# Graph layer set-up: later P products, W1a in halves, a third raw weight buffer and another order of loads

### What does this kernel compute?

```python
h = relu(layernorm(x))                       # x: 1250 x 512
# first graph layer, 20000 edges (dst sorted)
ef  = concat([h[src], h[dst], edge_attr])    # W1 = W1a over W1b over W1c
m   = mish(mish(ef @ W1 + b1) @ W2 + b2)
agg = segment_sum(m, dst)
u   = mish(concat([h, agg]) @ W3 + b3)       # W3 = W3a over W3b
x   = x + layernorm(h + u @ W4 + b4) * gamma0 + beta0
# second graph layer
h   = relu(layernorm(x))
y   = h @ Ws.T + segment_mean(h[src], dst) @ Wn.T + bias
out = x + layernorm(y) * gamma1 + beta1
```

### Which lines change?

It moves P products, gives W1b a raw buffer of its own, loads and splits W1a in two halves, and changes the order of loads, of the splits of W3b and W4, and of the first gathers. The groups' turned rows get a fourth place (in memory that group 3 and 4 of P's result use later).

```diff
-P_EARLY = 2
-P_BANK = [6, 6, 6, 2, 4]
+P_EARLY = 1
+P_BANK = [6, 2, 6, 2, 4]
+HT = [0, 3, 2, 0, 1]
+W_RAW = [0, 1, 2, 1, 0, 1, 0, 1]
...
+        late_keep_at = top[0] + (NG - 2) * 4 * GW * 4
+        w_raw.append(nc.alloc_sbuf_tensor_at("w_raw2", [P, C, D], F32, offset=late_keep_at))
...
 # SyncE
-            load_w(0)
+            for h in range(2):
+                sp.dma_start(w_raw[0][:, 2 * h:2 * h + 2, :],
+                             w["W1a"][2 * h * P:2 * (h + 1) * P, :].rearrange("(c p) n -> p c n", p=P)
+                             ).then_inc(s_w1a[h], 16)
             load_w(1)
+            load_w(2)
+            h_out(0, True)
             for c in range(C):
                 sp.dma_start(b3col[:, c:c + 1], v["b3"][0, c * P:(c + 1) * P].rearrange("(p a) -> p a", a=1)
...
-            load_w(2)
             load_w(3)
-            h_out(0, True)
-
+            h_out(1, True)
             sp.wait_ge(s_ix, 5)
             sp.dma_start(base_d.rearrange("o (a b) -> (o a) b", b=1), dr_base[:]).then_inc(s_based, 16)
             sp.dma_start(max_d.rearrange("o (a b) -> (o a) b", b=1), dr_top[:]).then_inc(s_based, 16)
+            tables_out(0, 0)
             sp.wait_ge(s_based, 32)
             sp.dma_start(base_b[:], base_d.partition_broadcast(P)).then_inc(s_basein, 16)
             sp.dma_start(max_row[:], max_d).then_inc(s_basein, 16)
-            tables_out(0, 2)
-            load_w(4)
-            load_w(5)
             tables_out(1, 2)
...
-            with sp.Fori(2, NG - 2) as g:
-                tables_out(g, 2)
-            tables_out(NG - 2, 1)
+            tables_out(2, 2)
+            load_w(4)
+            load_w(5)
+            tables_out(3, 1)
             tables_out(NG - 1, 0)
 # GpSimd
             gather_a(0, 0)
-            gather_a(0, 1)
+            gather_a(0, 1, rows=(0,))
             gather_b(0, 0)
+            gather_a(0, 1, rows=(1,))
             gather_b(0, 1)
-            pool.wait_ge(s_pps, NG - 1)
-            pool.memset(agg_row[:, 2 * C * GW:], 0.0).then_inc(s_zero, 1)
-            pool.wait_ge(s_pps, NG)
-            pool.memset(agg_row[:, 0:2 * C * GW], 0.0).then_inc(s_zero, 1)
...
+            pool.wait_ge(s_pre1, 1)
+            gather_a(0, 2)
+            pool.wait_ge(s_pps, NG - 2)
+            pool.memset(agg_row[:, 2 * C * GW:], 0.0).then_inc(s_zero, 1)
+            gather_b(0, 2)
+            pool.wait_ge(s_pre1, 2)
+            gather_a(0, 3)
+            ends_of(0, 4)
+            pool.wait_ge(s_pps, NG)
+            pool.memset(agg_row[:, 0:2 * C * GW], 0.0).then_inc(s_zero, 1)
+            gather_b(0, 3)
+            step(0, 4)
+            step(0, 5)
 # ScalarE
-            for g in range(P_EARLY, NG):
+            for g in range(P_EARLY, NG - 1):
                 p_out(g)
...
             step(0, -1, second=False)
+            p_out(NG - 1)
             step(0, 0, second=False)
 # VectorE, first products
-            split_w(0)
+            w1a_high(0)
             hT_parts(0, 0)
-            low_w(0)
+            w1a_low(0)
+            w1a_high(1)
+            w1a_low(1)
+            hT_parts(0, 1)
             split_w(1)
-            hT_parts(0, 1)
             low_w(1)
             split_w(2)
             low_w(2)
 # VectorE, first edges
+                for j in range(2):
+                    dve.wait_ge(s_gb[0][j], 16)
+                split_w(4)
+                low_w(4)
                 cap1(0, 0)
...
+                split_w(5)
+                low_w(5)
+                tail1(0, 0)
+                h1_high(0, 0, first=True)
...
-                tail1(0, 0)
-                h1_high(0, 0, first=True)
...
-            for k in (4, 5):
-                split_w(k)
-                low_w(k)
 # TensorE
             def nodes0(g, ahead, behind):
-                split_done(pe, "W1a")
                 a_product(g, 0)
+                if not behind:
+                    a_product(g, 1)
                 if g < P_EARLY:
                     p_product(g)
                 split_done(pe, "W1b")
                 b_product(g, 0)
                 if ahead:
                     h_turned(g + 1)
-                a_product(g, 1)
+                if behind:
+                    a_product(g, 1)
                 b_product(g, 1)
...
-            for g in range(P_EARLY, NG):
+            for g in range(P_EARLY, NG - 1):
                 p_product(g)
...
                 adj(0, 0, first=True)
                 z1(0, 0, first=True)
+                p_product(NG - 1)
                 adj(0, 1)
                 z1(0, 1)
```

More of the change, by code:

```diff
@@ L230, in build @@
                                                  offset=agg_at + (2 * k + 1) * C * GW * 4))
+        hT_hi.append(nc.alloc_sbuf_tensor_at("hT_hi3", [P, C, GW], F32R, offset=late_keep_at))
+        hT_lo.append(nc.alloc_sbuf_tensor_at("hT_lo3", [P, C, GW], F32R, offset=late_keep_at + C * GW * 4))
         psum = ctx.enter_context(nc.psum_tensor("psum", [P, 8, D], F32))
@@ L241, in build @@
         s_vec4 = sem("last_vectors_in")
-        s_wraw = [sem(f"w_raw_in{i}") for i in range(2)]
+        s_wraw = [sem(f"w_raw_in{i}") for i in range(3)]
+        s_w1a = [sem(f"w1a_half_in{h}") for h in range(2)]
         s_xin = [sem(f"x_in{j}") for j in range(2)]
@@ L264, in build @@
         s_wlo_dve = sem("first_w_lo_ready")
+        s_w1ahi = sem("w1a_halves_hi_ready")
+        s_w1alo = sem("w1a_halves_lo_ready")
         s_ix = sem("index_steps")
@@ L367, in split_done @@
             k = W_ORDER.index(k) if isinstance(k, str) else k
-            if k == BY_POOL:
+            if k == 0:
+                eng.wait_ge(s_w1alo, 2)
+            elif k == BY_POOL:
                 eng.wait_ge(s_wlo, 1)
             else:
-                eng.wait_ge(s_wlo_dve, k + 1 if k < BY_POOL else k)
+                eng.wait_ge(s_wlo_dve, k if k < BY_POOL else k - 1)
         def apart(eng):
@@ L387, in load_w @@
             def load_w(k):
[L389 to L392, removed]
+                if k >= 3:
+                    split_done(sp, max(i for i in range(k) if W_RAW[i] == W_RAW[k]))
+                sp.dma_start(w_raw[W_RAW[k]][:], w[W_ORDER[k]].rearrange("(c p) n -> p c n", p=P)
+                             ).then_inc(s_wraw[W_RAW[k]], 16)
             def load_ea(m, c):
@@ L404, in _, with h_out @@
             sp.dma_start(id_h[:], ident_h).then_inc(s_idh, 16)
-            load_w(0)
+            for h in range(2):
+                sp.dma_start(w_raw[0][:, 2 * h:2 * h + 2, :],
+                             w["W1a"][2 * h * P:2 * (h + 1) * P, :].rearrange("(c p) n -> p c n", p=P)
+                             ).then_inc(s_w1a[h], 16)
             load_w(1)
+            load_w(2)
+            def h_out(g, more):
+                for j in range(2):
+                    n = 2 * g + j
+                    sp.wait_ge(s_h, n + 1)
+                    sp.dma_start(tab_h[bass.ds(n * P, P), :], hout[j][:]).then_inc(s_tabh[j], 16)
+                    if more:
+                        sp.dma_start(xin[j][:], x[bass.ds((n + 2) * P, P), :]).then_inc(s_xin[j], 16)
+            h_out(0, True)
             for c in range(C):
@@ L551, in split_w @@
                 slot = W_SLOT[W_ORDER[k]]
-                pool.wait_ge(s_whi, k + 1)
-                pool.tensor_tensor(w_lo[slot][:], w_raw[k % 2][:], w_hi[slot][:].bitcast(F32),
+                pool.wait_ge(s_whi, k)
+                pool.tensor_tensor(w_lo[slot][:], w_raw[W_RAW[k]][:], w_hi[slot][:].bitcast(F32),
                                    ALU.subtract).then_inc(s_wlo, 1)
@@ L562, in ends_of, with gather_a @@
                 pool.tensor_copy(idx_ab[c // 2 % 2][:], ends_i[:, bass.ds(4 * k + c, 2), :]).then_inc(s_idx, 1)
-            def gather_a(k, c):
+            def gather_a(k, c, rows=(0, 1)):
                 q = c % 2
@@ L568, in gather_a @@
                 apart(pool)
-                for j in range(2):
+                for j in rows:
                     pool.indirect_dma_start(
@@ L601, in _ @@
             gather_a(0, 0)
-            gather_a(0, 1)
+            gather_a(0, 1, rows=(0,))
             gather_b(0, 0)
+            gather_a(0, 1, rows=(1,))
             gather_b(0, 1)
-            agg_row = aggT[:].rearrange("p c e -> p (c e)")
-            pool.wait_ge(s_pps, NG - 1)
-            pool.memset(agg_row[:, 2 * C * GW:], 0.0).then_inc(s_zero, 1)
-            pool.wait_ge(s_pps, NG)
-            pool.memset(agg_row[:, 0:2 * C * GW], 0.0).then_inc(s_zero, 1)
             def step(k, c):
@@ L620, in step @@
                 gather_b(k, c)
-            with pool.Fori(0, (PAIRS - 3) // 4) as k:
+            agg_row = aggT[:].rearrange("p c e -> p (c e)")
+            pool.wait_ge(s_pre1, 1)
[11 more added lines that the diff above has]
+            step(0, 5)
+            with pool.Fori(1, (PAIRS - 3) // 4) as k:
                 for c in range(2, 6):
@@ L681, in nodes0 @@
                     h_rows(g + 1)
+                early = not behind or not ahead
                 a_out(g, 0)
```

(64 more changed lines are left out.)

### Where does the old version spend its time?

The page is one execution under the profiler, slowest core; times in us unless marked ns, Lnnn a source line. Parts: engine busy times, 40 slices in busy tenths (PEclk is TensorE's granted clock), DMA queues, the critical chain, the costliest instruction groups (busy, mean ns, idle before and its releaser), DMA issues. The chain is left out here.

```text
span 1077.1 us, 19166 instructions
## 1 busy us (share of the span) xinstructions
PE 1027.1 (95%) x6042; PEld 899.0 (83%) x6042; DVE 905.5 (84%) x1648; ACT 735.7 (68%) x818; POOL 527.1 (49%) x396
## 2 busy tenths in 40 slices
PE   5999699999999999999999999999999977999997
PEld 4779588888888888888888888888888866887785
DVE  5445399999999999999999999999999978776365
ACT  1321398888888888888888888888888844443221
POOL 0304766666666666666666666666665220311110
PEclk9999899999999999999999999999999988999999
DMA  8463566666656666666666666566667552211043
GB/s 279 171 213 103 115 139 135 138 129 130 134 129 130 135 131 134 128 134 132 128 139 130 128 136 131 130 132 138 129 129 192 129 122 79 73 60 56 16 140 105
DMA packets 83551, 138.92 MB, mean 129 GB/s; under 512 B 25074, under 2 KB 36034, under 8 KB 83522
## 3 DMA queue, kind: packets, MB, share of 16 engines
q0 software_dynamic: 35392, 88.04, 40.0%
q1 hardware_dynamic: 48130, 50.51, 15.0%
HBM read 122.84 MB, written 15.66 MB: 129 GB/s over the span
## 5 line engine op out<-in xcount | busy, mean ns | idle before, releaser
L581 POOL DMA_INDIRECT ga<-tab_b,idx_ab x158 | 257.6, 1631 | 149.6 <-DMA ga<-tab_a,idx_ab 121.1
L570 POOL DMA_INDIRECT ga<-tab_a,idx_ab x158 | 206.6, 1307 | 134.7 <-PE psum L1494 89.8
L1511 PE MATMUL psum<-w_hi,h_hi 128*128 128x512 f32 x632 | 254.6, 403 | 0.0
L1511 PE MATMUL psum<-w_lo,h_hi 128*128 128x512 f32 x632 | 247.7, 392 | 0.0
L1532 PEld LDWEIGHTS psum<-onehot,r 128*128 128x128 f32 x1264 | 153.0, 191 | 6.0
L1516 PE MATMUL psum<-w_hi,h_lo 128*128 128x512 f32 x632 | 156.3, 389 | 0.7 <-DVE h_lo L993 0.7
L699 ACT ACTIVATE r<-psum 128x1024 f32<-128x1024 f32 x79 | 81.3, 1029 | 104.7 <-PE psum L1494 104.7
L1532 PE MATMUL psum<-onehot,r 128*128 128x48 f32 x1264 | 148.4, 270 | 0.0
L1516 PEld LDWEIGHTS psum<-w_hi,h_lo 128*128 128x128 f32 x632 | 118.5, 188 | 25.9 <-DVE h_lo L993 1.4
L1511 PEld LDWEIGHTS psum<-w_hi,h_hi 128*128 128x128 f32 x632 | 119.0, 188 | 23.7 <-DVE h_hi L986 0.2
L1511 PEld LDWEIGHTS psum<-w_lo,h_hi 128*128 128x128 f32 x632 | 119.0, 188 | 23.6
(11 more groups left out here) (138 smaller groups left out, 2026.6 us busy)
## 6 DMA issues: line engine op xcount, KB each, us to landing
ea_raw<-ea_t SPq DMA_DIRECT2D x158, 64.0 KB, 3.0
adj_d<-adjT SPq DMA_DIRECT2D x10, 320.0 KB, 5.3
adj_in<-adj_d SPq DMA_DIRECT2D x10, 320.0 KB, 3.5
xin<-x SPq DMA_DIRECT2D x10, 256.0 KB, 5.5
tab_h<-hout SPq DMA_DIRECT2D x10, 256.0 KB, 5.4
tab_a<-a_sb SPq DMA_DIRECT2D x10, 256.0 KB, 4.3
tab_b<-b_sb SPq DMA_DIRECT2D x10, 256.0 KB, 4.2
xt<-x SPq DMA_DIRECT2D x10, 256.0 KB, 3.1
```

Source lines behind the costliest of these rows:

```text
L570: pool.indirect_dma_start(out=ga[q][:, j, :], out_offset=None, in_=tab_a, in_offset=bass.IndirectOffsetOnAxis(ap=idx_ab[c // 2 % 2][:, q, ...
L581: pool.indirect_dma_start(out=ga[q][:, j, 0:D], out_offset=None, in_=tab_b, in_offset=bass.IndirectOffsetOnAxis(ap=idx_ab[c // 2 % 2][:, q ...
L1511: pe.matmul(o, h1_hi[q][:, k, j * P:(j + 1) * P], part[slot][:, k, :], start=k + i == 0, stop=False)
```

### What were the times without the change?

| what | value |
|---|---|
| median of 3 runs | 1080.99 us (1078.47 to 1082.86) |
| profiled execution, its own time | 1078.91 us |
| its span in the trace | 1077.1 us |
| TensorE matmul busy | 1027.1 us, 95% |
| VectorE busy | 905.5 us, 84% |
| ScalarE busy | 735.7 us, 68% |
| GpSimd busy | 527.1 us, 49% |

### What did the forecast say?

TensorE, with holes, was taken to bound the changed stretch, the edge loop behind it keeping its pace. Start 5.8 us plus 9 us around z1(0) minus 1.3 us gave 13.5 us, so 1067.5 us, between 1060.5 and 1075.

### Did it help?

The kernel now needs 1.0% less time.

| | before | changed |
|---|---|---|
| median | 1079.73 us (4 runs, 1076.31 to 1082.86) | 1068.07 us (4 runs, 1066.87 to 1069.50) |
| ratio, 95% interval | | 0.9898 [0.9881, 0.9916] |
| profiled execution: span | 1077.1 us | 1065.8 us |

What follows compares the result with a forecast made beforehand.

Steps and rivals of the forecast that it cites:

- The first A product needs about 2.3 us less; W1b's own buffer and the earlier x close 2.9 us of gaps: 5.8 us.: At the start: 2.3 us less VectorE work before the first A product, about 3.5 us from TensorE's gaps with the clock.
- Moving group 1's P product lets the tables end 5.8 us earlier.: In the set-up: group 1's P product goes behind the tables; they end 5.8 us earlier, so gathers start earlier.
- The gathers get shorter, so z1(0) finds its rows ready, and group 4's product fills the wait: 7 us of idle time and 2 us by the clock.: From 110 to 130 us, around z1(0): four gather issues take 7.5 instead of 11.2 us; TensorE regains 9 us in all.
- I take off 1.3 us: Deduction of 1.3 us: tighter A and B products of group 1, and W3b and W4 splits around the first cap and tail.
- what I had added up (14.8 us): Set-up savings before the deduction: 5.8 us at the start plus 9 us of idle time and clock around z1(0).
- everything behind the first tail as kept: In the edge loop: it is full, gets no new work and keeps its pace, so only set-up savings count.
- It would end slower if loads and stores in the one queue limited the tables.: Slower case: W3b and W4 loads precede groups 3 and 4's stores, splits delay the first tail 7 us; about 1084 us, chance 0.03.

### Why the prediction came out right, and where its reasons did not

The forecast was 1067.5 us (1060.5 to 1075) with faster as by far the likeliest; measured were 1068.07 us against 1079.73 us, ratio 0.9898 [0.9881, 0.9916]. That the two times lie 0.6 us apart is in part luck: a gain of 13.5 us was forecast, from 1080.99 us, and 11.7 us were measured, from 1079.73 us.

**The cause.** The kernel gains because TensorE loses 12.2 of 24.2 us of idle time, and 3.1 us of low clock, between its start and z1 of pair 1 (its start on the edges of pair 1); 4 of these 15.3 us are lost again behind it. Of the parts that were put back one at a time, two lose most of it. One of them I did not name: the loads of x of group 2 now stand ahead of the stores of the windows' bases, for whose landing SyncE's queue waits some 6 us. With that one block put back the kernel took 1077.55 us (ratio 0.9983), TensorE idled 6.12 us at 45 us, its clock was 0.67 from 40 to 50 us, and the tables ended 9.5 us later. The other is group 4's P product behind z1 of pair 0: put back ahead of it, 1077.71 us. The early load is no gain by itself (1079.21 us alone, 1.0002), nor are the moves of the P products by themselves (1082.15 us, 1.0019), since they take away the work that had hidden the late rows (TensorE then idled 5.29 us for them). Even the early load and the P moves together gave no more than 1078.83 us (0.9994). So the 1% is a joint effect, and what the third ingredient is stays open. That last kernel lacked six things that the changed one has: the new start (W1a in halves, W1b's own buffer, the first rows of x early), the late splits of W3b and W4, the two A products of group 0 ahead of its P product, the later loads of W3b and W4, the second half of the gather of A for pair 1 moved behind B for pair 0, and VectorE's first tail ahead of its next key one-hots. The first two cost nothing when put back one at a time, but were not put back together; the other four were not run by themselves.

**"The first A product needs about 2.3 us less; W1b's own buffer and the earlier x close 2.9 us of gaps: 5.8 us."** The first A product did begin 2.3 us earlier (10.87 against 13.17 us), but not all by VectorE's work: 1.5 us are the shorter cast and subtraction, 0.8 us that the first cast could begin earlier (7.58 against 8.36 us). The tables ended 10.6 us earlier, of which group 1's product explains 5.8, so that 4.8 us were left for the start in the traces. But with W1a whole, W1b in the shared buffer and the first rows in the old order, all put back, the kernel took 1068.14 us, the same as the changed one (1068.07), and TensorE did not wait for W1b, as two A products and a P product stood ahead of B. The earlier x of group 1 could not act in full either: ScalarE took those rows up at 24.81 instead of 27.62 us, held until then by the last of the loads of constants. In the trace that part was worth 2.8 us at the tables, in the medians nothing that can be told. This term was mis-sized.

**"Moving group 1's P product lets the tables end 5.8 us earlier."** This step failed as it stands. With the moves of the P products as the only edit, the tables ended 4.6 us later than before (97.7 against 93.1 us, in one execution each), and VectorE waited 6.04 us for x of group 2. It holds only with those loads early. I read group 1's product as work that is merely in the way, and did not ask which wait ends beside it: VectorE's wait of 4.16 us for x, until 44.77 us, was in the same trace.

**"The gathers get shorter, so z1(0) finds its rows ready, and group 4's product fills the wait: 7 us of idle time and 2 us by the clock."** The mechanism is there: z1(0) did not wait, the second gather took 0.97 us instead of 3.15 us, and between the tables' end and z1(1) TensorE idled 0.6 instead of 9.0 us: 8.4 us back, where I had 7. Its busy time there, without the 5.8 us of the product that had moved in, fell by about 2 us with the clock (0.90 to 1.00), where I had 2. Of the parts, the splits of W3b and W4 cost nothing when put back beside the first gathers (1067.69 us), although the gathers took 3.15 and 2.72 us again and z1(0) waited 2.2 us. Group 4's product put back by itself cost 9.6 us (1077.71 us), but together with the splits only about 3 us (1070.74 against 1067.69 us). The two belong together: with the splits behind the first gathers, an unfilled gap is made longer by them (TensorE waited 6.4 us for the first tail, and 2.7 us with the splits put back too).

**"I take off 1.3 us" for tighter groups and for the splits around the first tail.** The lead of 15.3 us at z1(1) was 13.3 us at pair 20 and 11.3 us at the end, so 4 us were given back; about half of it in the first pairs, where TensorE waits 1.3 us for a cast and 1.1 us for gathered rows. The 15.3 us were near what I had added up (14.8 us); the losses were three times the 1.3 us, as I had taken everything behind the first tail as kept. Of the second half nothing more is known than that TensorE was busy 3.2 us longer from pair 20 to the end, with a lower clock in the last part (0.66 against 0.92 in the ten us from 850 and from 863 us).

**"It would end slower if loads and stores in the one queue limited the tables."** That was the right place for the risk and the wrong transfers. The stores of groups 3 and 4 behind W3b and W4 held nothing up that shows; the queue's wait for the landing of two stores of 0.3 KB did, in the kernels that asked for x behind it, and the change had already moved the loads of x of group 2 ahead of it.

### What carries over to other kernels?

Before moving work off a stretch of the bottleneck engine, look at what the other engines wait for during that stretch: work that is "in the way" may be what hides a late transfer, and then the move pays only together with an earlier request. In a queue that issues in order, a wait for a store's landing delays every load behind it, however small the store; put loads ahead of such a wait, and other stores between. And undo parts in pairs as well as singly: here single edits put back cost 0, 0, about 6 (likely, not shown), 9.5 and 9.6 us, which do not add up to the 11.7 us of the whole, and one that cost 0 and the one that cost 9.6 us together cost 2.7 us.

### What did the runs show of the hardware?

- A cast on VectorE of 128x2048 float32 to fp32r took 1.22 us by itself and 4.50 us when GpSimd's clearing of 128x3072 (2.67 us) began 0.75 us after it, behind an indirect gather that was under way when the cast began; it ended 1.08 us after the clearing. In the changed kernel the cast of 128x1024 took 2.85 us instead of 0.69, beside such a clearing:

```profile
108.45 2.85 DVE L1023 CAST h_hi<-h1f 128x1024 fp32r<-128x1024 f32 x1
```

```profile
108.06 2.69 POOL L632 MEMSET aggT<- 128x3072 f32 x1
```

  The clearing ends at 110.75 us, the cast 0.55 us later, as if it had run only behind it. The Trainium skill says so in "SBUF — State Buffer", section "Who interferes with whom": VectorE in a two-port mode and GpSimd share one pair of ports, and who issues second "fully blocks (not throttle)". The two lengths here agree with that.

- GpSimd's gathers are slow beside VectorE's splits. With the splits put back, the second gather of A took 3.15 us from 88.19 us, beside a subtraction (87.79 to 90.08 us) and a cast (90.00 to 91.22 us), and the third 2.72 us from 91.65 us, beside a subtraction that ended at 93.55 us; with the splits elsewhere each took 0.97 or 0.95 us.

- The stores of the windows' bases, 0.3 KB each, landed 3.4 and 6.6 us after their issue in the kernel before, 3.7 and 6.2 us in the changed kernel with x of group 2 late again, on a nearly idle set of DMA engines (mean share 0.02 and 0.03 from 30 to 40 us). The Trainium skill, "DMA: Bandwidth & Descriptors", section "Anatomy of one DMA — SWDGE (gpsimd) path", gives a fixed cost of about 2 us for a transfer on GpSimd's path, and warns that completion can take long when HBM is written. These stores are on SyncE's path, and the second took three times that; the measurement decides. Their data is one element of 4 bytes in each of 80 partitions; whether that makes them slow was not tried.

- The part up to the end of the tables differs by 4.5 us between two executions whose code is the same up to there (82.5 and 86.9 us; two more with the same code there: 82.9 and 84.1 us). In the slower one the last of the constants, for which ScalarE waits before group 1, and x of group 2 landed later. A single trace can't price an edit of 2 to 3 us in it.
